# Sixteen of 98 node tiles summed from gathered rows and edge one-hots, 82 tiles left to the dense product

### What is the reference?

```
x0 = x                                        # 12500 nodes x 64, float32
for _ in range(3):                            # three graph layers
    summed = segment_sum(x[src], dst, 12500)  # 412500 edges, sorted by dst
    x = summed / max(count of edges by dst, 1)
x = layernorm(x0 + x)
...                                           # edge MLPs, flux, a last segment sum, layernorm
```

### What was edited?

The first 16 tiles (8 pairs) leave the dense product; 41 chunks remain. Each of the 16 tiles takes a fixed span of 35 x 128 edges, loaded in `find_nodes` from where its edges begin. In each layer GpSimd gathers the source rows (three bf16 parts, 384 bytes) of 128 edges at a time, VectorE compares the edges' destinations with a ramp (`pick`), which gives one-hots, and TensorE multiplies one-hots and rows (`edge_sums`). A block is 14 gathers, one compare and 14 matmuls; there are 40 blocks a layer, one beside each chunk but the first, and two buffers of rows and of one-hots. So that the next layer can gather, each layer's result is also written to device memory (`x_parts_2`, `x_parts_3`). The four buffers of `low` and `high` (`HOTS`) stay.

```diff
+HQ = 8
+DP = PAIRS - HQ
+GC = 35
+SPAN = GC * P
+GB = 7
+PARTS = GC // GB
+BLKS = HQ * PARTS
...
# find_nodes, GpSimd
-                    for j in range(g * JG, (g + 1) * JG):
+                    for j in range(g * JG if i < 2 else max(2 * HQ, g * JG), (g + 1) * JG):
...
# find_nodes, SyncE
+            for t in range(2 * HQ):
+                at_edge = sp.value_load(first_at[0:1, t:t + 1], min_val=0, max_val=E - SPAN)
+                for to, e in ((src_at, src), (span_dst.rearrange("p (t c) -> p t c", c=GC), dst)):
+                    sp.dma_start(to[:, t, :], e[bass.ds(at_edge, SPAN)].rearrange("(p c) -> p c", c=GC)).then_inc(spans_in, 16)
...
+def gather_rows(pool, XP, src_at, rows, used, fetched, before):
+
+    for b in range(BLKS):
+        k, m = b // PARTS, b % PARTS
+        if before + b >= 2:
+            pool.wait_ge(used, before + b - 1)
+        for i in range(2):
+            for d in range(GB):
+                at = m * GB + d
+                pool.indirect_dma_start(rows[:, b % 2, i * GB + d, :], None, XP.rearrange("p (j c) -> (p j) c", c=3 * C),
+                                        bass.IndirectOffsetOnAxis(ap=src_at[:, 2 * k + i, at:at + 1], axis=0))\
+                    .then_inc(fetched[b % 2], 16)
...
+def pick(dve, b, sel, values, near_at, used, sel_ready, before):
+
+    m = b.place % PARTS
+    if before or not early(b, 2):
+        dve.wait_ge(used, before + b.c - 1)
+    ids = near_at[:, bass.ds(b.fifth, 1), m * GB:(m + 1) * GB, :].rearrange("p k c i -> p (k c) i")
+    dve.tensor_tensor(sel[:, b.b2, :, :, :], values[:, 0:P, :].unsqueeze(1).broadcast_to([P, GB, P, 2]),
+                      ids.unsqueeze(2).broadcast_to([P, GB, P, 2]), ALU.is_equal).then_inc(sel_ready, 1)
+
+
+def edge_sums(pe, b, sel, rows, edge_acc, sel_ready, fetched, edge_made, used, layer):
+
+    m = b.place % PARTS
+    pe.wait_ge(fetched[b.b2], 16 * 2 * GB * (layer * BLKS // 2 + b.turn2 + 1))
+    pe.wait_ge(sel_ready, layer * BLKS + b.c + 1)
+    if m == 0 and not early(b, 1):
+        pe.wait_ge(edge_made, layer * HQ + b.fifth)
+    for i in range(2):
+        for d in range(GB):
+            mm = pe.matmul(edge_acc[:, i, 0:3 * C], sel[:, b.b2, d, :, i], rows[:, b.b2, i * GB + d, :],
+                           start=(m == 0 and d == 0), stop=(m == PARTS - 1 and d == GB - 1))
+    mm.then_inc(used, 1)
...
# first_layer, VectorE, in the loop over the blocks k of one-hots
+                    if k == 2 and not early(h, 1):
+                        pick(dve, h.back(1), sel, values, near_at, used, sel_ready, 0)
+                    if k == 6 and h.place % PARTS == 0 and not early(h, 1):
+                        edge_finish(h)
-            chunks(dve, step, PAIRS, 2)
+            chunks(dve, step, DP, 2 * PARTS)
...
# first_layer, TensorE, in the loop over the quads s of a chunk
+                    if s == 17:
+                        edge_sums(pe, h.back(1), sel, rows, edge_acc, sel_ready, fetched, edge_made, used, 0)
-            chunks(pe, step, PAIRS, 2)
+            chunks(pe, step, DP, 2 * PARTS)
...
# later_layers
+        @block.gpsimd
+        def _(pool):
+            gather_rows(pool, XP2, src_at, rows, used, fetched, 0)
+            pool.wait_ge(tabled, 16 * (DP + 1))
+            gather_rows(pool, XP3, src_at, rows, used, fetched, BLKS)
...
                     for half in range(2):
+                        if half and not early(h, 1):
+                            edge_sums(pe, h.back(1), sel, rows, edge_acc, sel_ready, fetched, edge_made, used, layer)
                         for j in range(J):
```

More of the change, by code:

```diff
@@ L89 @@
 assert J % JG == 0 and CH > NB and P == 128 and J < P and T % BLK == 0 and 2 * SLOTS == P and JG % 2 == 0
+assert GC % GB == 0 and BLKS == DP - 1 and DP % 2 == 1 and BLKS % 2 == 0 and PARTS == 5
 CLEARS = 101
@@ L103, in __init__ @@
         self.turn4 = r * (ring // 4) + place // 4
+        self.fifth = r * (ring // 5) + place // 5
     def before(self):
@@ L197, in build_program @@
             find_nodes(nc, x, src, dst, nvec, XP, FIRST, DST, SRC2, SLOT, ET, NEAR16, BASE, BASE_F, src_f, first_row, ident, ones,
-                       cnt, has, rcnt, end_idx, start_idx, beyond)
-        general = nc.values_load(beyond[0:1, 0:1], min_val=0, max_val=3 * P)
+                       cnt, has, rcnt, end_idx, start_idx, beyond, src_at, near_at)
+        general = nc.values_load(beyond[0:1, 0:1], min_val=0, max_val=4 * P)
         with nc.If(general == 0):
@@ L213, in build_program @@
             nc.all_engine_barrier()
+        held.close()
         with nc.Else():
@@ L417, in find_nodes @@
 def find_nodes(nc, x, src, dst, nvec, XP, FIRST, DST, SRC2, SLOT, ET, NEAR16, BASE, BASE_F, src_f, first_row, ident, ones,
-               cnt, has, rcnt, end_idx, start_idx, beyond):
+               cnt, has, rcnt, end_idx, start_idx, beyond, src_at, near_at):
     with semaphores(nc) as sem_, ExitStack() as ctx:
@@ L513, in _ @@
             pe.matmul(any_ps[:, 0:1], ones[:, :], big[:, :], start=True, stop=True).then_inc(told, 1)
[L514 to L517, removed]
+            for d in range(DP):
+                q = HQ + d
+                pe.wait_ge(masked, 2 * q // JG)
+                if d >= 2:
+                    pe.wait_ge(taken, d - 1)
                 for i in range(2):
-                    mm = pe.matmul(turned_ps[q % 2][:, i, :], picked[:, 2 * q:2 * q + 2, :, i].rearrange("p j s -> p (j s)"),
+                    mm = pe.matmul(turned_ps[d % 2][:, i, :], picked[:, 2 * q:2 * q + 2, :, i].rearrange("p j s -> p (j s)"),
                                    ident_bf[:, :], start=True, stop=True)
@@ L574, in _ @@
             act.wait_ge(second_tile, 2)
[L575 to L578, removed]
+            for d in range(DP):
+                act.wait_ge(turned, d + 1)
+                act.activation(turned_sb[:, d, 0, :], turned_ps[d % 2][:, 0, :], ACT.Copy)
+                act.activation(turned_sb[:, d, 1, :], turned_ps[d % 2][:, 1, :], ACT.Identity, bias=high_base[:, 0:1])\
                     .then_inc(taken, 1)
@@ L715, in _ @@
             o.link(dve.tensor_tensor(big[:, :], big[:, :], wide[:, :], ALU.add))
+            o.link(dve.tensor_tensor(big[:, :], big[:, :], past[:, :], ALU.add))
             dve.tensor_tensor(big[:, :], big[:, :], most[:, :], ALU.add).then_inc(asked, 1)
[L718 to L723, removed]
+            for g in range(2 * HQ // JG, NG):
+                js = slice(max(2 * HQ, g * JG), (g + 1) * JG)
+                n = js.stop - js.start
+                dve.wait_ge(fetched[2][g], 16 * n)
+                o.link(dve.tensor_tensor(mask[:, 0:n, :], slot_id[:, :].unsqueeze(1).broadcast_to([P, n, SLOTS]),
+                                         cnt[:, js].unsqueeze(2).broadcast_to([P, n, SLOTS]), ALU.is_lt))
+                o.link(dve.scalar_tensor_tensor(picked[:, js, :, 0], picked[:, js, :, 0], 1.0, mask[:, 0:n, :], ALU.add, ALU.mult))
                 dve.sem_inc(masked, 1)
@@ L754, in first_layer @@
         xp = sb("xp", [P, 2, 3, C], BF16)
+        rows = sb("rows", [P, 2, 2 * GB, 3 * C], BF16)
+        sel = sb("sel", [P, 2, GB, P, 2], BF16)
         count = [ctx.enter_context(nc.psum_tensor(f"one_count{s}", [P, 2, 512], F32)) for s in range(2)]
         acc = [ctx.enter_context(nc.psum_tensor(f"one_acc{i}", [P, 512], F32)) for i in range(2)]
+        edge_acc = ctx.enter_context(nc.psum_tensor("one_edge_acc", [P, 2, 512], F32))
         listed, hot_ready, counted, taken, issued, storing = (
@@ L767, in _ @@
                       allow_small_or_imprecise_dtypes=True).then_inc(listed, 1)
+            gather_rows(pool, XP, src_at, rows, used, fetched, 0)
         @block.sync
@@ L775, in store, with table @@
                              win[:, h.b, :, :, :].rearrange("p h j n -> p (h j n)")).then_inc(stored[h.b], 16)
+            def table(h):
+                sp.wait_ge(made, h.c + 1)
+                sp.sem_inc(storing, 1)
+                sp.dma_start(XP2[:, bass.ds((h.c + HQ) * 6 * C, 6 * C)],
+                             new[:, bass.ds((h.c + HQ) * 2, 2), :].rearrange("p j c -> p (j c)")).then_inc(tabled, 16)
             def step(h):
@@ L783, in step @@
                 if not early(h, 2):
-                    store(h.before().before())
-            chunks(sp, step, PAIRS, 2)
-            for c in range(PAIRS - 2, PAIRS):
+                    store(h.back(2))
+                if not early(h, 3):
+                    table(h.back(3))
+            chunks(sp, step, DP, 2)
+            for c in range(DP - 2, DP):
                 store(Chunk(0, c, 2))
+            sp.wait_ge(edge_made, HQ)
+            sp.dma_start(XP2[:, 0:HQ * 6 * C], new[:, 0:2 * HQ, :].rearrange("p j c -> p (j c)")).then_inc(tabled, 16)
+            for c in range(DP - 3, DP):
+                table(Chunk(0, c, 2))
             for b in range(2):
-                sp.wait_ge(stored[b], 16 * len(range(b, PAIRS, 2)))
+                sp.wait_ge(stored[b], 16 * len(range(b, DP, 2)))
```

(111 more changed lines are left out.)

58 lines of the change are left out of this document (45 added, 13 removed).

### What did one profiled run look like?

One profiled execution on the slowest core, in us unless ns is written; L12 is line 12 of the kernel. 1 busy time (PEld: TensorE's weight loads), 2 busy tenths in 40 slices (PEclk: granted clock), 3 DMA queues, 4 the chain that ended last, 5 costly groups with the idle time before them and its releaser, 6 DMA issues. The chain is left out here.

```text
span 8120.6 us, 221405 instructions
## 1 busy us (share of the span) xinstructions
PE 6193.8 (76%) x84069; PEld 5214.7 (64%) x84471; DVE 3387.7 (42%) x6011; ACT 3033.4 (37%) x5425; POOL 3479.4 (43%) x3551
## 2 busy tenths in 40 slices
PE   0159999999999999975777777777777777777770
PEld 0149999999999999942555555555555555555550
DVE  5469999992111000054333333333333333333337
ACT  0169999992000000011443433444334434344440
POOL 6720000000000000003777777777777777777760
PEclk9999999999999999976888888888888888888885
DMA  5222222224455545533555555555555555555554
GB/s 114 69 103 123 113 113 113 121 121 175 194 202 198 198 195 200 199 91 94 136 137 136 136 137 137 136 137 136 137 136 136 137 137 137 136 136 136 137 124 148
DMA packets 582284, 1137.03 MB, mean 140 GB/s; under 512 B 364135, under 2 KB 412967, under 8 KB 561108
## 3 DMA queue, kind: packets, MB, share of 16 engines
q1 hardware_dynamic: 413120, 666.18, 24.4%
q0 software_dynamic: 164192, 439.34, 22.1%
q10 hardware_dynamic: 4164, 20.53, 0.8%
HBM read 901.14 MB, written 224.54 MB: 139 GB/s over the span
## 5 line engine op out<-in xcount | busy, mean ns | idle before, releaser
L1475 POOL DMA_INDIRECT edge_rows<-node_table,edge_et x3224 | 3141.2, 974 | 983.5 <-issue 942.3
L933 PE MATMUL two_acc<-x_parts,two_win 128*128 128x192 bf16 x19208 | 1587.2, 246 | 17.3 <-DMA two_win<-adjacency 14.3
L933 PEld LDWEIGHTS two_acc<-x_parts,two_win 128*128 128x128 fp8e4 x19208 | 1586.5, 98 | 17.9 <-issue 17.7
L1219 POOL COPY node_row<-node_x 128x512 f32<-128x512 f32 x13 | 8.2, 630 | 3226.1 <-DVEq L1259 3210.4
L881 ACT ACTIVATE one_win<-one_count 128x784 fp8e4<-128x784 f32 x1568 | 1285.2, 824 | 94.2 <-PE one_count L844 2.6
L1662 DVE TENSOR_TENSOR edge_zx<-edge_zp,edge_rows 128x512 f32<-128x512 f32 x403 | 279.0, 692 | 2129.6 <-ACT edge_z L1574 2069.0
L1503 PE MATMUL edge_mp<-edge_h,edge_W 128*128 128x512 f32 x1612 | 1104.7, 823 | 0.0
L1561 ACT ACTIVATE edge_yc<-edge_rows 128x512 f32<-128x512 f32 x403 | 254.0, 630 | 2198.6 <-DMA edge_rows<-node_table,edge_et 2187.5
L830 PE MATMUL one_acc<-x_parts,one_win 128*128 128x192 bf16 x9604 | 1024.8, 245 | 0.5 <-ACT one_win L881 0.5
L1535 PE MATMUL edge_seg<-edge_seg,edge_edge_now 128*1 128x66 f32 x6448 | 295.7, 230 | 845.9 <-ACT edge_seg L1590 845.2
L844 PE MATMUL one_count<-one_high,one_low 128*128 128x196 bf16 x6272 | 808.5, 250 | 49.2 <-ACT one_win L881 27.2
(11 more groups left out here) (267 smaller groups left out, 10407.7 us busy)
## 6 DMA issues: line engine op xcount, KB each, us to landing
two_win<-adjacency SPq DMA_DIRECT2D x98, 3136.0 KB, 10.2
adjacency<-one_win SPq DMA_DIRECT2D x49, 3136.0 KB, 9.3
edge_near<-near_ids SPq DMA_DIRECT2D x403, 192.0 KB
edge_rows<-node_table,edge_et POOLq DMA_INDIRECT x3224
node_sums<-edge_seg SPq DMA_DIRECT2D x806, 33.0 KB
end_sums<-node_sums SPq DMA_DIRECT2D x7, 1848.0 KB
edge_yd<-y_parts SPq DMA_DIRECT2D x806, 12.0 KB
end_own<-node_table SPq DMA_DIRECT2D x7, 1820.0 KB
```

The source lines that it names most:

```text
L933: mm = pe.matmul(acc[b][:, half * 3 * C:(half + 1) * 3 * C], win[:, b, half, j, :].bitcast(FP8), now[:, j, :], start=(j == 0), stop=(j == ...
L1475: pool.indirect_dma_start(rows[:, h.b, t, :], None, T5, bass.IndirectOffsetOnAxis(ap=et[:, h.b, 0, t:t + 1].bitcast(I32), axis=0))\
```

### How fast was the old version?

| what | value |
|---|---|
| time, median of three runs | 8124.79 us (8119.08 to 8131.51) |
| the profiled execution's own time | 8124.19 us |
| its span in the trace | 8120.6 us |
| PE busy over the span | 6193.8 us (76%) |
| DVE busy | 3387.7 us (42%) |
| ACT busy | 3033.4 us (37%) |
| POOL busy | 3479.4 us (43%) |
| dense matmuls of the first layer, first and last start | 522.0 and 1889.3 us |
| dense matmuls of layers two and three, first and last start | 1903.8 and 3493.7 us |

### What was expected?

The prediction took TensorE to bound all three layers, with GpSimd setting the pace of layers two and three after the change. It summed 8125 - 135 - 92 - 15 = 7883 us, between 7815 and 7980.

### Did it help?

New time over old: 0.9648, so faster.

The changed kernel takes 7838.75 us (median of 8 runs, 7828.96 to 7857.66) where the kernel before takes 8128.5 us beside it (8 runs, 8119.08 to 8131.51): a ratio of 0.9648, 95% interval 0.9637 to 0.9658. It is 290 us faster.

A forecast was written before the change was run, and what follows sets the result against it.

The forecast's parts named there:

- TensorE sets the first layer's time: First layer: TensorE bounds it, as all three layers, at 28.1 us a chunk before; the change adds 1.2 us a chunk.
- The first layer's chunk: First layer: 30.3 us a chunk, 41 chunks and the last product 1258 us where 49 made 1393, 135 saved.
- Gathers stretch under VectorE's two-input operations, one gather for each: First layer: GpSimd gets about one gather for each VectorE operation, near 14 in a chunk.
- The slower outcome: First layer: one gather per pair of compares, 14 take 42 us, layer about 1700 us, kernel 8320; slower given 0.06.
- GpSimd sets the pace of layers two and three: Layers two and three: 14 gathers take 18.2 us, more than the 17.4 of a chunk with its block; 92 us saved.
- Ahead of the layers: Before the first layer: sixteen gathers fewer save 20 us, of which new span loads cost some 5; 15 us in the sum.

### Why was the prediction right?

The main cause is that TensorE bounds all three graph layers in the kernel before, and has eight of 49 chunks less dense product to do. A kernel with those eight chunks taken out, no edge work in their place and the old loop body of two chunks takes 224 us less in the first layer and 258 us less in layers two and three. The edge route gives back 57 and 164 us of that, and the kernel ends 290 us faster, at 7838.75 us where 7883 was forecast (range 7815 to 7980).

- **TensorE sets the first layer's time: right.** Taking 12 of the 14 edge matmuls out of each block of the first layer shortened it by 42.8 us; 12 x 40 matmuls of 82.8 ns, the dense line's time for one, are 39.7. The 57 us that the edge route costs there are its 560 matmuls (46 us) and 11 us at two turns of the loop.
- **The first layer's chunk, put at 30.3 us and 135 us of gain: the term that was mis-sized.** The steady chunk is 29.3 us and the gain was 167 us. The forecast named 1.2 us of matmuls for TensorE, on top of 28.1 us, and for VectorE a compare of 1.1 us and a fifth of a mean; it took 30.3 us, 1.0 us above TensorE's sum, without working that part out, because VectorE had little idle time. Only TensorE's part counts: 28.2 us before, 1.16 us of matmuls, 29.3 us. Without the compares of 38 of 40 blocks the first layer took 1233 us against 1230. VectorE's one-hots run ahead of TensorE through four buffers, and in the changed kernel it still stood 63 us waiting for TensorE to free one. The error is 41 us over 41 chunks; the two turns of the loop, which the forecast did not have, hid 11 us of it.
- **Gathers stretch under VectorE's two-input operations, one gather for each: right, and harmless.** In the first layer a gather took 1.47 us against 0.97 in the later layers. Fourteen of them with their gaps (14 x 1.77, 24.8 us) fit into 29.3, and GpSimd waited 185 us for TensorE. The slower outcome, one gather for two compares and 1700 us for the first layer, did not come: the layer took 1230.
- **GpSimd sets the pace of layers two and three: right in layer three and in part in layer two, with the size (92 us forecast, 94 measured).** The forecast was 14 gathers of 0.997 us with gaps of 0.30, 18.2 us a block; GpSimd took 18.2 us a block and waited 3.7 us in all for TensorE to free a buffer. That the number is the same is in part luck: a block without a stop took 17.5 us, next to the 17.4 of TensorE's chunk, and stops of GpSimd (2.1 to 7.3 us, eight in the two layers), which the forecast did not have, made up about half of the rest, longer gathers the other. With 12 gathers a block in place of 14, at unchanged matmuls, the two layers fell from 1496 to 1449 us and TensorE's waits for rows from 16 to one; that this edit also moves fewer rows leaves a share of the transfers possible. In layer two TensorE waited for rows only near the middle (2007 to 2086 us): GpSimd had begun two blocks ahead, and at TensorE's two turns of the loop its lead grew again, from 8.1 to 13.9 us and from 7.5 to 14.5. Most of the waits, and 33 of the 47 us, are in layer three.
- **What the edge route costs in layers two and three: 164 us, 47 of them the two gathers.** The other 117 us stand in the kernel with 12 gathers. They are 93 us of the 1120 matmuls at 82.8 ns, 18 us at the four turns of the loops (chunks of 21.3, 24.2, 20.1 and 21.4 us where 17.3 is the rule) and 6 us at the first block of layer three, which takes 23.7 us.
- **Ahead of the layers: 15 us forecast, 19 measured.** Sixteen gathers at 1.25 us are 20 us; the 5 us set down for the new span loads did not show.
- **Not in the forecast: the turns of the loops.** The change makes the loop body ten chunks instead of two, since a span of edges has five blocks and buffers come in twos. Without edge work that cost 36 us of time (7652.94 against 7616.8 us). In the changed kernel the trace shows the same stops, two in the first layer, with chunks of 34 us where 29.3 is the rule; there they were not taken out by a run.

### What carries over to other kernels?

Where engines look almost equally busy, added work costs time only on the one that the others wait for, and the waits tell which one that is: in the kernel before, 100.4 of the 113.0 us that VectorE stood idle ahead of its one-hots were spent waiting for TensorE. Before work moves from a bound engine to a free one, compare the free engine's cadence (time of one plus the gap, 1.25 to 1.3 us for a gather here) with the time that the bound engine will need for a step after the change, since the two can cross: 17.4 us of TensorE's work met 18.2 us of gathers. Lengthening a loop body to make indices constant had a price at each turn here: 36 us over six turns.

### What did the runs show of the hardware that was not expected?

At the turns of the ten-chunk loop TensorE stood still for up to 4.41 us with no engine to wait for (in the kernel without edge work); with a body of two chunks no chunk stood out at a turn, and the instruction queue moved 492 packets instead of 750. The Trainium skill says in "Runtime: NRT & Kernel Launch", section "Instruction fetch mechanics", that a taken branch to a target outside the fetched window must fetch it before execution goes on, and that TensorE holds 2048 instructions. As an estimate from that page and the kernel's counts, two chunks of the first layer (324 matmuls and as many weight loads each) are 1296 instructions and fit into 2048, ten are 6480 and do not; that the kernel with the long body stops at its turns and the other does not agrees with it. The page gives the window as two pages, and two of its blocks of 256 instructions would hold neither body; the runs do not bear that reading out. That the stop is the fetch itself is not shown by a run.

A stop cost more than its length, because the granted clock fell with it. In the kernel without edge work TensorE ran at 1.00 of full speed up to a turn, was busy 0.87 us of the 4 us from 1064 us, in which the clock began to fall (0.95), and was granted 0.50 from 1068 to 1077 us, the lower of its two levels (1.2 of 2.4 GHz). TensorE's gaps there sum to 7.5 us, and the two chunks there took 9.6 us longer than two others (36.4 and 29.6 us against 28.2). The same is seen after the wait for rows at the start of layer three. TensorE's timeline in the changed kernel, and the granted clock of the stretch behind that wait:

```profile
2489.57 2.42 PE L1002 MATMUL two_edge_acc<-two_rows,two_sel 128*128 128x192 bf16 x14 [5.13 <-DMA two_rows<-x_parts,src_at]
```

```profile
2490.00:2493.00 3.00, 3.00 (x21) 2.83 (x20) 0.00 (x0) 0.00 (x0) 2.37 (x3) 0.50 0.23 43
```

The 14 edge matmuls took 2.42 us there, against 1.32 us of the same 14 at full speed later in the layer:

```profile
2586.20 1.32 PE L1002 MATMUL two_edge_acc<-two_rows,two_sel 128*128 128x192 bf16 x14
```
